# Filler matmuls of a zero tile at six waits of TensorE, in a four-block image network on eight cores

## The diff under test

Six groups of filler matmuls are added on TensorE. Each filler multiplies the zero tile (128x32, bf16) into 32 rows of a bank of PSUM (128x512 moving, bf16) that nothing reads before it is written again. Five groups are in the mix and write the upper half of ps[2]: 16 ahead of the wait for the cumulative sums' input, 10 ahead of the wait for the copied cumulative sums (behind two new waits, for the readers of that bank), 10 between the first chunk's exponents and its transposes, 6 between the first output projection and the last sum of squares, 12 between that sum and the second output projection. The sixth, of 14, stands between the norm and the convolution of the top-30 block.

```diff
@@ mix_pe @@
             conv_bc(taps[:AHEAD])
 
 
+            keep_clock(16, bank(5))
             pe.wait_ge(b_da, 7)
             pe.wait_ge(b_d1, 1)
             for c in range(NCH):
...
+            pe.wait_ge(b_hi, 1)
+            pe.wait_ge(b_res, 1)
+            keep_clock(10, bank(5))
             pe.wait_ge(b_csc, 2)
             exponents(0)
+            keep_clock(10, bank(5))
             pe.wait_ge(b_si, 5)
             turn(0)
             for c in range(NCH):
...
             norm_sum(1, Y[:, :, half(1)], b_yx, NCH, b_mu)
             out_proj(0)
+            keep_clock(6, bank(5))
             norm_sum(1, SQ, b_sq, 2, b_va)
+            keep_clock(12, bank(5))
             out_proj(1)
@@ block.tensor, once per image @@
                     norm_pe(pe, norms)
+                    keep_clock(14, bank(6))
                     conv_pe(pe, written)
```

## The program it belongs to

```python
x = x + attention(_gn(x), ...)
x = x + selective_scan_block(_gn(x), ...)
x = x + topk_masked_depthwise_conv(_gn(x), ...)
# the mix: 384 channels, 12 heads of 32, 32 states, 8 chunks of 128 tokens
z, xBC, dt = split(_gn(x) @ in_proj_w.T)
xBC = silu(depthwise_conv3x3(xBC) + conv_b)          # 384 channels of x, 32 of B, 32 of C
dt = softplus(dt + dt_bias)
dA_cs = cumsum(dt * A) within each chunk
att = (C_i . B_j) * exp(dA_cs_i - dA_cs_j) * dt_j, causal
y = att @ x + C . state * exp(dA_cs) + D * x         # state goes from chunk to chunk
y = layer_norm(y) * norm_w + norm_b
x = x + (y * z) @ out_proj_w.T
```

## Baseline

| what | value |
|---|---|
| median of 3 runs | 1485.59 us (1481.48 to 1490.18) |
| the profiled execution's own time | 1484.91 us |
| span in the trace, slowest core (core 0) | 1483.1 us (the cores: 1467.2 to 1483.1) |
| mean granted clock of TensorE, core 0 | 0.876 of full |
| TensorE busy / VectorE busy, core 0 | 75% / 77% |
| sixteen fillers in one go at full clock (TensorE timeline, 769.45 us) | 3.63 us |
| eight fillers in one go at half clock (TensorE timeline, 764.60 us) | 3.59 us |

### One profiled run, no edit

How to read it: one execution, slowest core, us unless ns; L and a number is a source line. 1 busy time by engine, 2 the same in 40 slices (tenths; PEclk the granted TensorE clock), 3 DMA queues, 4 the chain that set the end, 5 groups by cost and what they waited for, 6 DMA issues and landing times. The chain is left out here.

```text
span 1483.1 us, 11541 instructions; the slowest of 8 cores (1467.2 to 1483.1 us)
## 1 busy us (share of the span) xinstructions
PE 1113.1 (75%) x3563; PEld 344.7 (23%) x3563; DVE 1135.0 (77%) x1271; ACT 532.1 (36%) x747; POOL 706.0 (48%) x359
## 2 busy tenths in 40 slices
PE   5999999917899899688549797456556656579886
PEld 2333322301122122122214342011111111233341
DVE  1745672267899899999878675899999997859573
ACT  2223444344566554555101431233333333002330
POOL 1000000037888778775405530888888883007420
PEclk9899999968999999789679798799889989776797
DMA  5000000399676886754600000897897740000000
GB/s 154 1 1 8 8 12 11 80 250 246 158 173 149 209 189 164 173 141 123 223 0 1 0 1 0 213 254 185 192 239 169 169 115 1 0 1 0 0 1 21
DMA packets 45965, 149.71 MB, mean 101 GB/s; under 512 B 9104, under 2 KB 9104, under 8 KB 45776
## 3 DMA queue, kind: packets, MB, share of 16 engines
q1 hardware_dynamic: 40816, 145.96, 39.5%
q10 hardware_dynamic: 5088, 3.02, 0.9%
HBM read 128.93 MB, written 18.40 MB: 99 GB/s over the span
## 5 line engine op out<-in xcount | busy, mean ns | idle before, releaser
L1475 POOL TENSOR_TENSOR arena<-arena 128x1024 f32<-128x1024 f32 x192 | 446.0, 2355 | 95.2 <-POOLq L2149 44.6
L1174 PE MATMUL ps<-arena,later_pack 128*32 128x512 f32 x768 | 351.6, 642 | 150.5 <-DVE arena L1405 98.9
L1391 DVE TENSOR_TENSOR_SCAN ps<-ps,arena 128x512 f32<-128x512 f32 (+1 forms) x224 | 361.8, 1621 | 26.3 <-ACT ps L1321 20.9
L1321 ACT ACTIVATE ps<-arena,later_pack 128x512 f32<-128x512 f32 (+1 forms) x288 | 234.5, 831 | 347.9 <-DVE arena L1405 285.2
L1405 DVE TENSOR_TENSOR arena<-ps,arena 128x512 f32<-128x512 f32 (+1 forms) x224 | 187.2, 863 | 0.0
L1034 DVE TENSOR_REDUCE arena<-ps 128x1 bf16<-128x512 f32 x192 | 120.8, 687 | 81.9 <-PE ps L721 81.1
L1174 PEld LDWEIGHTS ps<-arena,later_pack 128*32 128x32 f32 x768 | 70.5, 115 | 426.6 <-issue 391.5
L754 PE MATMUL ps<-arena 64*128 64x512 f32 x384 | 120.1, 657 | 46.9 <-ACT arena L944 24.9
L944 ACT ACTIVATE arena<-ps 128x512 f32<-128x512 f32 x192 | 103.8, 593 | 132.0 <-PE ps L754 120.5
L1491 POOL TENSOR_TENSOR arena<-arena 128x1024 f32<-128x1024 f32 x40 | 94.0, 2351 | 62.8 <-DVE arena L1391 59.7
L666 POOL TENSOR_TENSOR XN<-XN,X 128x512 f32<-128x512 f32 (+1 forms) x8 | 10.1, 1266 | 221.8 <-DMA X<-softmax_denominators 221.7
(11 more groups left out here) (184 smaller groups left out, 1304.3 us busy)
## 6 DMA issues: line engine op xcount, KB each, us to landing
arena<-scan_dt SPq DMA_DIRECT2D x96, 512.0 KB, 5.9
arena<-scan_dtu SPq DMA_DIRECT2D x96, 512.0 KB, 7.6
arena<-scan_bc SPq DMA_DIRECT2D x32, 512.0 KB, 10.4
scan_dt<-arena SPq DMA_DIRECT2D x8, 512.0 KB, 7.2
scan_dtu<-arena SPq DMA_DIRECT2D x8, 512.0 KB, 10.8
scan_dt<-arena SPq DMA_DIRECT2D x8, 256.0 KB
scan_dtu<-arena SPq DMA_DIRECT2D x8, 256.0 KB, 11.1
XN<-arena SPq DMA_DIRECT2D x24, 64.0 KB, 2.4
```

What stands on the lines that cost most here:

```text
L1174: mm = nc.tensor.matmul(ps[3][32 * q:32 * q + 32, HALF * h:HALF * h + HALF], sel_y[:, r, :], step[:, i % NBUF, HALF * h:HALF * h + HALF], ...
L1321: nc.scalar.activation(decay_place(i, p, last), dt_slots[i // 2 % dt_ring][:, cols], ACT.Exp, scale=v_na[:, at:at + 1]).then_inc(m_da, 1)
L1391: nc.vector.tensor_tensor_scan(h, rate[:, way], h_in[:, o], first if p else 0.0, ALU.mult, ALU.add).then_inc(m_h, 1)
L1475: pool.tensor_tensor(step[:, i % NBUF, :], du_slots[i // 2 % du_ring], Bb[2 * (k // 2) + f], ALU.mult).then_inc(m_bu, 1)
```

## A guess before measuring

Each mix was taken as a chain between engines, with TensorE mattering where another engine waits for it. Terms 4.0 + 3 + 2 = 9 us, taken as 8 for the slowest core, gave 1477.5 us, range 1469 to 1486.

## Timing with the edit

Run time stayed within half a per cent, down by 0.35%.

| | before | with the fillers |
|---|---|---|
| median of 20 runs | 1486.51 us | 1481.70 us |
| the profiled execution's own time | 1484.91 us | 1480.86 us |
| span in the trace, slowest core | 1483.1 us (core 0) | 1479.1 us (core 3) |
| mean granted clock, slowest core | 0.876 | 0.892 |

The ratio is 0.9965, with a 95% interval of 0.9954 to 0.9977: the kernel is 0.35% faster, about 5 us. The page of the kernel after begins so; the last line gives the shares of the chain of work that ended last.

The account below looks back on a forecast made before the run.

Parts of the forecast that it names:

- the first step: B and C convolution, image 1: 16 fillers fill the 3.36 us gap, at most 4.0 us come back, bounded by VectorE.
- 3 us for the first chunk: First chunk, at clock 0.50: full clock halves TensorE's work, part overlapped and gaps remaining; 1.5 us an image, 3 in all.
- 2 for the end: Last projection: twelve fillers bring it near 5.5 us, gaining 2.4; six ahead cost 1.4; net 1.0 an image, 2 in all.
- The 14 ahead of the top-30 convolution: Top-30 block: fourteen fillers before its convolution run beside VectorE's own share of that block; nothing gained.
- The discount for the slowest core: Whole kernel: slowest core decides and the others lost the clock in other places, so 8 us taken from 9.
- The road to a slower kernel: Mixes: leftover gaps still drop the clock, fillers delay the chain some 2 us an image, 1489 us; slower by over 0.5%: 0.08.

## Review

### Why the prediction held, and which of its steps did not

The prediction was 1477.5 us, 1469 to 1486, and the kernel took 1481.70. The direction and the first step were right; the gain was 5 us where 8 were forecast. The main cause of the gain is one group of six, the 16 fillers ahead of the cumulative sums: they keep the clock up through the convolution of B and C, which on some cores ran at half clock for 22.45 us. Two further terms, 3 us for the first chunk and 2 for the end, were mis-sized, and the range was wide enough to hold that. By its chances the prediction leaned a little to faster by over 0.5% (0.48 against 0.44 for within 0.5%); it was 0.35%.

- **Main cause: the convolution of B and C in image 1.** The prediction said that 26 small matmuls at half clock cost 22.45 us for 11.37, that VectorE's share of the same work hides all but 4.0 us of it, and that 16 fillers bring that back in image 1 alone. Measured: the stretch from the sums to the first chunk's transposes fell from 30.26 to 26.2 or 26.3 us on the four of eight cores that had this convolution at half clock (the slow convolution), and by about 0.1 us on the others. With those 16 fillers alone the kernel took 0.9957 of the time before (0.9931 to 0.9983), and with the other five groups and not these, 1.000 (0.997 to 1.003). Of the 3.3 us that the mix of image 1 fell in the mean of the cores, the 16 alone give 2.7.
- **Why the fillers do it.** The prediction had the gap of 3.36 us as the cause. That is half of it: the clock fell behind that gap in all 16 readings of the kernel before, but in 12 of them it was back by about 1.1 us into the 64x64 matmuls at the latest, and only in the other four did it stay at 0.50 through 22 us of matmuls without a pause. That it was these four on these cores, all in image 1, is not explained. With the gap left open and the fillers put right ahead of that convolution, it took 11.37 us in all 16 readings. The Trainium skill, "TensorE: Matmul & The Clock Gate", section "HAM oscillation — how this bites in real kernels", says that an idle gap throttles the array again and that the work behind it starts cold; by that rule, the sums behind the gap of 3.36 us run at half clock, and the trace agrees (3.3 to 3.7 us for 1.98). Not every matmul then brings the clock back: 26 back-to-back f32 matmuls of 64x64 weights did not in 22.45 us, while fillers ahead of them did within 1.0 to 1.4 us; and where ten fillers came directly behind such a convolution (the other five groups without the 16), the clock came back during them on all three cores.
- **The step that failed: 1.5 us an image in the first chunk.** The prediction read the half clock of the first chunk on one core in image 1, took it for both images, and counted on TensorE's work to shorten the chunk. Measured: before, that chunk took 14.7 us on three of the four cores with the slow convolution, and 13.1 to 14.0 in the other 13 readings. On those three cores it fell to 13.1, 13.1 and 13.9 us, and with the 16 fillers alone to 13.7 to 14.0. In the mean of image 1 it was 13.98 us before, 13.59 with the 16 alone and 13.35 with all groups, so the two groups of ten are worth 0.2 us there; in image 0 it was 13.35 before and 13.53 after, so nothing. The reason is a wait that the prediction left out. The second ten do bring the clock back, and the chunk's first transposes take 0.55 us for 0.90; but the second chunk's start 5.18 us later before and 5.06 to 5.19 us later after, behind ScalarE's exponentials and VectorE's product. TensorE's wait for these grows from 1.8 us to 2.8 to 3.3, and behind it the clock is at half again in all 16 readings.
- **The other mis-sized term: 1.0 us an image at the end.** It was 2.4 for the last projection less 1.4 for the six fillers. The six cost 1.40 (the sum that follows starts 1461.32 - 1459.92 later), as forecast. The projection takes 6.24 us at full clock, not 5.5: twelve matmuls start some 0.52 us apart, as the other projection's 6.22 us had shown already. So 1.66 us came back, not 2.4. From the first of the two projections to the last matmul 20.39 us became 20.15 in the mean of the cores in image 1, and 20.33 became 20.11 in image 0.
- **The 14 ahead of the top-30 convolution: nothing.** The prediction put them at nothing, and without them the kernel took 1481.44 us.
- **The sum by image.** For image 1 the prediction's terms add up to 6.5 us, and on the three cores named above the mix fell by 6.0 to 6.8 us. Part of that agreement is luck, since 0.8 to 1.0 us of it lies in the later chunks, which had no term. For image 0 they add up to 2.5 us, and its mix kept its 155 to 156 us.
- **The discount for the slowest core.** The prediction took 1 us off for cores that lose the clock elsewhere. In the profile of the kernel before, the four cores with the slow convolution spanned 1479.0 to 1483.1 us and the others 1467.2 to 1479.7, so the slowest was one that had something to regain. How often that is so in other executions is open.
- **The road to a slower kernel** was that all gaps still drop the clock while fillers delay the chain. A part of it is real: with the other five groups and not the 16, the two groups of ten delay the transposes by another 4 us on the cores with the slow convolution, and nothing is gained. With the 16 in place it doesn't arise.

What stays open: without the six fillers the end of the mix was 1.3 us shorter in 14 of 16 readings, yet the kernel took 1482.17 us, not less, and only the mean of the eight cores' spans was lower, by 2 us; two cores of that profile ran at a clock of 0.81 there, and what brings that clock on was not settled.

### What to carry to other kernels

A filler is worth its place where a long run of matmuls that does not bring the clock back follows a gap (here 26 in f32 with 64x64 weights) and another engine waits for them; before counting, take off what the other engines' share of the same stage hides, here 7 of 11 us. Ask too what TensorE waits for next: in the first chunk a faster TensorE only waited longer for VectorE. Read the stage on every core and in every repetition: the slowest core's page showed 22.45 us as if it were the rule, and four of sixteen had it. Where a group leaves a gap of 3.6 us open, the clock falls in what is left. Shortening the gap ahead of the sums to 1.5 us was enough in all readings of that kernel, but that is no safe length: twice, behind matmuls at a clock of 0.81, it was at half behind 1.48 and 0.95 us.

### What the runs showed of the hardware

- The granted clock did not come back to full during 26 back-to-back f32 matmuls of 64x64 weights and 512 columns, 22.45 us long, in 7 readings of the kernels without fillers ahead of them (four of 16 before, three of 16 with all groups but the 16). The same matmuls did not lose a full clock either: with the clock at full at their start they took 11.37 us every time.
- Fillers of 128x32 bf16 weights, all zero, did bring it back: 1.0 to 1.4 us into the group of 16 in the six readings in which the clock was still at half, behind sums of 3.7 us. Directly behind the 22.45 us of convolution, ten of them brought it back in three of three readings.
- A gap of 3.36 us was followed by half clock in 16 of 16 readings before, one of 1.53 us or less in none of 16 with eight fillers in it. With 16 fillers behind the sums, two readings had half clock behind gaps of 1.48 and 0.95 us, both where the clock ahead of the gap was 0.81 and not 1.00.
- A third value of the granted clock, 0.81, with matmuls 1.2 times as long (3.44 us for 2.84), stood in two of the eight profiles. It came on two neighbouring cores at a time: without the six fillers on cores 2 and 3 (from 560 us on) and on 0 and 1 (at the end), with the fillers moved on cores 4 and 5 (from about 355 us on) and on 6 and 7 (from 1278 us on). The Trainium skill, "TensorE: Matmul & The Clock Gate", section "Seeing it yourself", tells of a peak-current limit that takes a die to 13/16 of the clock when three of its cores run dense matmuls; 13/16 is 0.8125, and the value agrees. That all four cores of a die have it together is not what is seen here: at the end of image 1 cores 2 and 3 had 1.00 (1457 to 1464 us) where 0 and 1 had 0.81. Each core's times are from the start of its own span, so the stretches are matched only roughly.
